# Moving the router's early work into the last attention batch, and the expert weights into other memory regions

### What does this kernel compute?

```python
m = _layernorm(x)                                   # per token
scores = sigmoid(m @ gate_w.T)                      # 16 experts
weights, picks = top_k(scores, 2); weights /= weights.sum()
for each expert e:  y_e = (silu(m @ w1[e].T) * (m @ w3[e].T)) @ w2[e].T
out = x + shared(m) + sum_k weights[k] * y_picks[k]
```

### What was edited?

- `mn` (the normed rows) and `w13` now lie over the query/key weights, `w2e` behind them; the router's small tiles lie over `wkvx`. `w13` is ordered by expert first.
- GpSimd builds the routing constants in slot 6 of the last batch, issues the shared experts' weights in slot 7 and the routed experts' weights ahead of the last division, instead of partly after the drain.
- The rows of batches 0 to 6 are loaded in two pieces during the last batch, straight into `mn`; VectorE takes their statistics in slots 4 and 5 and norms them in place in slot 7 and the first slot of the drain.
- TensorE transposes and gates batches 0 to 6 between the pieces of the drain; the picks of those batches come before the last projection's result is added.
- After the drain only the last batch is left: statistics, norm, transpose, gate. Its ranks and the tile table are computed between the first units of the shared experts (`u` = 2, 4, 6), the table with one tile for each partition and two small matmuls instead of wide VectorE operations.
- `mTl` is computed by GpSimd, the shared result is saved by ScalarE, and GpSimd adds it to a fresh copy of the rows, `x_fin`.
- `xs` gets room for 31 more tiles instead of one after the 16 regions, all cleared.

The memory regions and the clears:

```diff
-        xs = nc.dram_tensor("xs", [NE * REGION + P, D], F32).ap()
+        xs = nc.dram_tensor("xs", [NE * REGION + MAXT * P, D], F32).ap()
-            w13 = sb("w13", [P, KB, 2, EXPERTS, IE], F32R, m)
-            x_all = sb("x_all", [P, NB, D], where=m)
             mn = sb("mn", [P, NB, D], where=m)
+            w13 = sb("w13", [P, EXPERTS, KB, 2, IE], F32R, m)
...
+            w2e = sb("w2e", [P, EXPERTS, 2, D], F32R, m)
...
             for e in range(NE):
                 clear(e)
-            sp.dma_start(xs[NE * REGION:NE * REGION + P], zeros[0:P]).then_inc(sem["zero_copied"], 16)
+            for i in range(3):
+                clear(NE + i)
+            sp.dma_start(xs[(NE + 3) * REGION:NE * REGION + MAXT * P], zeros[0:MAXT * P - 3 * REGION]).then_inc(sem["zero_copied"], 16)
             next_norm(0, slice(2, 3))
...
             next_ctile(NB - 1)
+            sp.wait_ge(sem["kv_mm"], (NB - 1) * UN + 3)
+            sp.dma_start(mn[:, 0:NB - 2], x_v[:, 0:NB - 2]).then_inc(sem["x_all_loaded"], 16)
             store_x3(NB - 2)
             next_add(NB - 1)
-
+            sp.dma_start(mn[:, NB - 2:NB - 1], x_v[:, NB - 2:NB - 1]).then_inc(sem["x_all_loaded"], 16)
             sp.wait_ge(sem["kv_mm"], NB * UN)
-            sp.dma_start(x_all[:, 0:NB - 1], x_v[:, 0:NB - 1]).then_inc(sem["x_all_loaded"], 16)
+            sp.dma_start(gw[:], gate_wT.rearrange("(k p) e -> p k e", p=P)).then_inc(sem["g_loaded"], 16)
+            store_x3(NB - 1)
+            sp.dma_start(x_fin[:], x_v[:]).then_inc(sem["x_fin_loaded"], 16)
```

GpSimd (weights, tables, `mTl`, scatters, sums):

```diff
+            def load_up(k, a, to, frm, loaded):
+                pool.dma_start(w13[:, to, k, a], w13_v[k, :, a, frm]).then_inc(loaded, 16)
+            def load_down(j, to, frm, loaded):
+                pool.dma_start(w2e[0:HB, to, j], w2_v[j, :, frm]).then_inc(loaded, 16)
+            def load_routed():
+                for k in range(KB):
+                    for a in range(2):
+                        load_up(k, a, slice(2, EXPERTS), slice(0, NE), sem["routed_loaded"])
+                for j in range(2):
+                    load_down(j, slice(2, EXPERTS), slice(0, NE), sem["routed_loaded"])
...
-                    if last and s == UN - 1:
-                        pool.wait_ge(sem["kv_mm"], NB * UN)
-                        pool.dma_start(gw[:], gate_wT.rearrange("(k p) e -> p k e", p=P)).then_inc(sem["g_loaded"], 16)
-                        load_up(2, 0)
                     if not (first and s == 0):
                         divide(n - 1, (s - 1) % 2)
+                    if last and s == UN - 2:
+                        pool.wait_ge(sem["kv_mm"], (NB - 1) * UN + 5)
+                        routing_tables()
+                        power(ers[:, 0:NB - 1], evr[:, 0:NB - 1], NB - 1, sem["e_var"], 1, sem["e_rstd"])
+                    if last and s == UN - 1:
+                        pool.wait_ge(sem["kv_mm"], (NB - 1) * UN + 7)
+                        load_shared()
...
             batch(NB - 1, False, True)
-            load_up(2, 1)
-            routing_tables()
+            pool.wait_ge(sem["kv_mm"], NB * UN)
+            load_routed()
             divide(NB * UN - 1, 1)
-            power(ers[:, 0:NB - 1], evr[:, 0:NB - 1], NB - 1, sem["e_var"], 1, sem["e_rstd"])
-            for g in range(2):
-                for k in range(KB):
-                    load_up(g, k)
-            pool.wait_ge(sem["r_mm"], NB * UN)
-            for j in range(2):
-                load_down(j)
+            pool.wait_ge(sem["r_mm"], NB * UN - 1)
+            for b in range(NB - 1):
+                split_batch(b)
             power(ers[:, NB - 1:NB], evr[:, NB - 1:NB], 1, sem["e_var"], 2, sem["e_rstd"])
...
             for b in range(NB - 1):
                 for i in range(2):
                     scatter(b, i)
+            split_batch(NB - 1)
             pool.wait_ge(sem["slots_done"], 2)
             for i in range(2):
                 scatter(NB - 1, i)
```

TensorE around the drain (before: drain, then transposes and gates of all batches, both ranks, then the experts):

```diff
-            for s in range(UN + 3):
+            for s in range(UN):
                 slot((NB - 1) * UN + s, s, NB - 1, False, True)
+            n = NB * UN
+            scores(n - 1, UN - 1)
+            transpose_p(n - 2, UN - 2)
+            out_proj(n - 3, UN - 3, NB - 1)
+            values(n - 2, UN - 2)
...
+            transpose_batch(0)
+            transpose_batch(1)
+            early_gate(0)
+            transpose_batch(2)
+            transpose_p(n - 1, UN - 1)
+            early_gate(1)
+            transpose_batch(3)
+            values(n - 1, UN - 1)
+            out_proj(n - 2, UN - 2, NB - 1)
+            for b in range(4, NB - 1):
+                early_gate(b - 2)
+                transpose_batch(b)
+            early_gate(NB - 3)
+            early_gate(NB - 2)
+            out_proj(n - 1, UN - 1, NB - 1)
             rank_first()
-            rank_last()
+            transpose_batch(NB - 1)
+            pe.wait_ge(sem["mT_hi"], NB)
+            gate(NB - 1, pL[:, 0:NE])
+            pe.wait_ge(sem["g_exp"], 1)
             pe.wait_ge(sem["x3_done"], NB)
-            pe.wait_ge(up_loaded[2], 16 * KB)
-            pe.wait_ge(sem["mT_lo"], NB)
+            pe.wait_ge(sem["shared_loaded"], 16 * 6)
...
                 if u == 2:
-                    pe.wait_ge(sem["down_loaded"], 32)
+                    rank_last()
+                if u == 4:
+                    tile_ends()
+                if u == 6:
+                    tile_rows()
...
                 if u == SHARED:
-                    for g in range(2):
-                        pe.wait_ge(up_loaded[g], 16 * KB)
+                    pe.wait_ge(sem["routed_loaded"], 16 * 6)
```

VectorE around the drain:

```diff
             for s in range(UN + 3):
+                if s == UN:
+                    row_max(NB * UN - 1, UN - 1)
+                    for b in range(4, NB - 1):
+                        expert_norm(b, 0, mn[:, b])
+                    start_quantise(NB * UN - 2, UN - 2)
+                    invert_sum(NB * UN - 1, UN - 1)
+                    finish_quantise(NB * UN - 2, UN - 2)
+                    continue
...
+                if s == UN + 2:
+                    sigmoids(early, 0)
+                    first_pick(early, 0)
+                    second_pick(early, 0)
                 slot((NB - 1) * UN + s, s, NB - 1, False, True)
-                if s == UN:
-                    dve.wait_ge(sem["x_all_loaded"], 16)
-                    expert_stats(early, 0)
-                if s == UN + 1:
-                    expert_norm(early, 0)
+                if s == 4:
+                    dve.wait_ge(sem["x_all_loaded"], 32)
+                    expert_stats(range(0, 4))
+                if s == 5:
+                    then(expert_stats(range(4, NB - 1)))
+                    expert_variances(early)
+                if s == 7:
+                    for b in range(4):
+                        expert_norm(b, 0, mn[:, b])
```

More of the change, by code:

```diff
@@ L145, in build @@
             steps = sb("steps", [P, NB], where=m)
[L146 to L149, removed]
+            nth = sb("nth", [P, 2], where=m)
+            tri = sb("tri", [P, 2, NE], where=m)
+            sb("rest_of_a_chunk", [P, (2560 - 4 * P - 4 * (2 * NE + NB + 2 + 2 * NE)) // 4], where=m)
+            w2e = sb("w2e", [P, EXPERTS, 2, D], F32R, m)
+            mT = sb("mT", [P, NB, KB, P], where=m)
+            choice = sb("choice", [P, 8, NB, NE], where=m)
+            chosen = sb("chosen", [P, NB, NE], BF16, m)
+            gw = sb("gw", [P, KB, NE], where=m)
             tops = sb("tops", [P, 8, NB], where=m)
@@ L514, in routing_tables @@
+            def load_routed():
+                for k in range(KB):
+                    for a in range(2):
+                        load_up(k, a, slice(2, EXPERTS), slice(0, NE), sem["routed_loaded"])
+                for j in range(2):
+                    load_down(j, slice(2, EXPERTS), slice(0, NE), sem["routed_loaded"])
             def routing_tables():
+                small_ints = dict(allow_small_or_imprecise_dtypes=True)
                 pool.memset(below[:], 1.0)
                 pool.memset(ones[:], 1.0)
-                pool.memset(upto[:], 1.0).then_inc(sem["consts_ready"], 1)
@@ L582, in _ @@
                 scatter(NB - 1, i)
-            pool.wait_ge(sem["places_done"], 1)
+            pool.wait_ge(sem["x_fin_loaded"], 16)
+            for b in range(NB):
+                pool.wait_ge(sem["ysh_done"], b + 1)
+                pool.tensor_tensor(x_fin[:, b], x_fin[:, b], ysh[:, b], ALU.add).then_inc(sem["x_sum_done"], 1)
+            pool.wait_ge(sem["picked"], 3)
             for q in range(4):
@@ L819, in transpose_batch, with gate, early_gate @@
                 mm.then_inc(sem["mT_mm"], 1)
-            def gate(b):
+            def gate(b, to):
                 pe.wait_ge(sem["mT_kept"], b + 1)
                 for k in range(KB):
-                    mm = pe.matmul(pG[:, b * NE:(b + 1) * NE], mT[:, b % 2, k], gw[:, k], start=(k == 0), stop=(k == KB - 1))
```

(116 more changed lines are left out.)

161 lines of the change are left out of this document (71 added, 90 removed).

### Where does the old version spend its time?

How to read it: one execution, slowest core, us unless ns; L and a number is a source line. 1 busy time by engine, 2 the same in 40 slices (tenths; PEclk the granted TensorE clock), 3 DMA queues, 4 the chain that set the end, 5 groups by cost and what they waited for, 6 DMA issues and landing times.

```text
span 726.1 us, 13214 instructions
## 1 busy us (share of the span) xinstructions
PE 568.1 (78%) x3539; PEld 490.8 (68%) x3539; DVE 586.4 (81%) x1384; ACT 442.5 (61%) x1848; POOL 344.6 (47%) x368
## 2 busy tenths in 40 slices
PE   3680704479999999999999999999999562999930
PEld 1360503368888888888888888888888461899920
DVE  4899998629988988998989988988888865578833
ACT  2526426358788787777788778778787330355510
POOL 2568465445554555645545545545544526100035
PEclk9895755679999999999999999999999955899975
DMA  8253034599600000000000000000000599224424
GB/s 294 98 194 97 29 93 139 185 304 337 204 1 23 9 7 14 7 7 14 7 14 7 7 17 4 7 14 0 9 16 3 176 298 181 79 81 154 146 87 130
DMA packets 37109, 63.45 MB, mean 87 GB/s; under 512 B 4944, under 2 KB 30528, under 8 KB 36416
## 3 DMA queue, kind: packets, MB, share of 16 engines
q1 hardware_dynamic: 29232, 49.06, 21.0%
q0 software_dynamic: 7840, 13.95, 10.4%
HBM read 47.90 MB, written 27.13 MB: 103 GB/s over the span
## 4 chain that ended last, share of the span: by engine, by line
PE 58%; DVE 22%; DMA 6%; issue 6%; POOL 4%; SPq 1%; ACT 1%; POOLq 0%; DVEq 0%; ACTq 0%
PE bank L776 8%; PE bank L765 7%; PE bank L717 6%; PE bank L729 6%; PE bank L750 6%; PE bank L743 6%; PE bank L869 5%; DMA w2e<-w2T 5%; PE bank L733 3%; PE bank L888 3%; PE bank L757 3%; DVE ym L1404 2%; POOL small L389 1%; DVE yb L1396 1%; POOL yg L534 1%
## 5 line engine op out<-in xcount | busy, mean ns | idle before, releaser
L389 POOL TENSOR_TENSOR small<-small,nhalf 128x2 f32<-128x2 f32 (+2 forms) x153 | 126.6, 839 | 131.0 <-DVE small L1370 106.5
L499 POOL TENSOR_TENSOR prob<-prob,small 128x512 f32<-128x512 f32 x64 | 67.9, 1061 | 96.0 <-DVE small L1390 96.0
L1074 ACT ACTIVATE prob<-bank,small 128x128 f32<-128x128 f32 x256 | 90.4, 370 | 7.4 <-DVE small L1385 6.9
L1065 ACT ACTIVATE qkT<-bank,small 128x512 f32<-128x512 f32 x64 | 49.9, 779 | 46.6 <-PE bank L743 46.6
L776 PE MATMUL bank<-wp_hi,zq 128*128 128x256 f32 x256 | 70.1, 307 | 7.2 <-DVE zq L1408 5.5
L1050 ACT ACTIVATE qn<-bank 128x128 f32<-128x128 f32 x256 | 67.0, 287 | 9.9 <-PE bank L717 9.9
L750 PE MATMUL bank<-qkT 128*128 128x128 f32 x512 | 67.6, 275 | 1.3 <-ACT qkT L1067 1.3
L750 PEld LDWEIGHTS bank<-qkT 128*128 128x128 f32 x512 | 65.0, 192 | 3.2 <-ACT qkT L1067 1.6
L765 PE MATMUL bank<-pTs,vv 128*128 128x256 f32 x256 | 66.2, 381 | 0.7 <-ACT pTs L1081 0.7
L743 PEld LDWEIGHTS bank<-ident,qn 128*128 128x128 f32 x384 | 41.8, 142 | 36.4 <-DVE qn L1376 30.8
L743 PE MATMUL bank<-ident,qn 128*128 128x128 f32 x384 | 54.7, 279 | 14.7 <-issue 9.2
(11 more groups left out here) (238 smaller groups left out, 1675.7 us busy)
## 6 DMA issues: line engine op xcount, KB each, us to landing
w<-w13T POOLq DMA_DIRECT2D x6, 1056.0 KB, 6.8
stage<-w_all SPq DMA_DIRECT2D x12, 512.0 KB, 4.0
stage<-wprojT SPq DMA_DIRECT2D x8, 512.0 KB, 3.5
xt<-xs SPq DMA_DIRECT2D x31, 128.0 KB, 2.1
ye<-ys SPq DMA_DIRECT2D x31, 128.0 KB, 2.0
w2e<-w2T POOLq DMA_DIRECT2D x2, 1584.0 KB, 29.6
wkvx<-w_kvxT SPq DMA_DIRECT2D x1, 2048.0 KB, 8.5
x_tok<-x SPq DMA_DIRECT2D x1, 1024.0 KB, 5.7
```

Of the source, the lines that this page charges most:

```text
L389: pool.tensor_tensor(dst, src, nhalf[:, 0:n], ALU.pow).then_inc(done, 1)
L499: pool.tensor_tensor(prob[:], prob[:], rinv[:, par].unsqueeze(2).to_broadcast([P, 4, P]), ALU.mult).then_inc(sem["p_done"], 1)
L1065: copy(qkT[:, 0:4], pTq[:, :].rearrange("p (h n) -> p h n", n=P), ACT.Identity, scale=qla[:, v, 0:1], bias=qla[:, v, 1:2])
L1074: mm = copy(prob[:, h], pS[:, h * P:(h + 1) * P], ACT.Exp, bias=nmx[:, s % 2, h:h + 1], accum_out=rsum[:, s % 2, h:h + 1])
```

### How fast was the old version?

| what | us |
|---|---|
| median of three runs | 730.94 (727.55 to 731.63) |
| the profiled execution's own time | 727.89 |
| span of the profiled execution | 726.1 |
| PE busy in the span | 568.1 (78%) |
| DVE busy | 586.4 (81%) |
| ACT busy | 442.5 (61%) |
| POOL busy | 344.6 (47%) |

### What happened to the run time?

New time over old: 0.9909, so faster.

The kernel after takes 724.83 us (median, 721.27 to 725.65) against 730.94 us before: a ratio of 0.9909, with a 95% interval of 0.9881 to 0.9936. That is 6.1 us faster, where 15 to 16 us were forecast.

The account below looks back on a forecast made before the run. The prediction took the post-drain chain (down-weight wait, step-by-step router) as the bound: 23 us won, less up to 5 us of stall and perhaps 3 us in the last batch, net 15 to 16 us; 715 us, range 703 to 725.

Parts of the forecast that it names:

- about 3: Last batch's scatters into `xs`: begin near 591 us, 16 x 1.27 = 20 us, then about 3 us to land; rows at 614 us.
- The weights taken off the chain: Before the shared experts: the wait for down weights until 617.4 us goes, so they start near 592 us, 25 us earlier.
- the way to a slower kernel: Routed weights in 704-byte runs take far over 33.8 us, first routed tile no earlier than 640 us: 739 us; slower 0.04.
- The drain taken as unchanged: End of the last batch: drain ends at 583.6 us; then about 8 us of statistics, transpose and gate before the shared experts.
- another 3 us: Inside the last batch: statistics, norms and twelve GpSimd weight DMA issues ahead of the last division cost perhaps 3 us.
- The shared stage mis-sized: Shared experts on TensorE ahead of the routed ones: last 23.2 us (617.4 to 640.7), to 615 us.
- The clears: Clearing `xs` grows from 16 to nearly 20 one-megabyte pieces; x_norm lands near 208 us, stalling VectorE up to 5 us.
- The tail: From the first routed matmul to the end: tiles, gathers and stores stay as they are.

### Why was the prediction wrong?

Forecast were 715 us and a gain of 15 to 16 us; measured were 724.83 us and 6.1 us. The direction was right, the size was not, and the time lies just inside the upper bound of 725.

Times from here on are counted from the store of batch 6's rows near the end of the attention loop (536.12 us into the profiled execution before, 541.77 us after), where nothing else is said.

**The main cause.** The first routed unit came at 94.2 us: 10.3 us earlier than before (104.5 us), where some 24 us were forecast (640.7 to 617 us in the trace before, which is 80.9 us on this count). What held it was TensorE's own work. The forecast had the shared experts start at 592 us (55.9 us on this count), which took the end of the drain (the three attention slots without new projections) as unchanged, and it had them last 23.2 us. They started at 65.6 us, 9.7 us later, and took 28.6 us, 5.4 us longer. TensorE was busy for 27.14 of these 28.64 us and went on to the first rows without a wait. The late start came from the drain: its last sum came at 59.9 us and not at 46.1 us as before, 13.8 us later.

Close behind stood a second limit that the forecast did not have. It had the scatters begin at 591 us (54.9 us) and the rows complete at 614 us (77.9 us); they began at 63.9 us, and the rows were there at 89.9 us. Of these 12 us, 9.0 are the later first scatter; the rest is the landing of the last one, 4.87 us where "about 3" were forecast, and the time until the load was issued. A load of 1 MB into `x_fin`, which the change adds, was issued by SyncE at 622.49 us of the trace and ran beside these last scatters; its part is not shown. But an earlier drain alone would have won nothing, because the transfers of the routed experts' weights then hold the scatters back. Four kernels show it:

| first routed unit, us after the store (median time) | all routed weights loaded | half of the routed down weights left out |
|---|---|---|
| last division behind the weight issues (the kernel after) | 94.2 (724.83) | 91.8 (720.19) |
| last division ahead of the routed weights | 94.4 (729.12) | 86.5 (715.52) |

With the division moved alone, the shared experts started 4.4 us earlier and the scatters were issued 4.4 us earlier, but the last scatter took 8.79 us to land, the rows came only 0.5 us earlier, and TensorE stood idle for 4.00 us until they came. (The traces of these two kernels end 182.4 and 182.0 us after the store; why the timed runs of the first lie 4 us higher stays open.) With half of the down weights left out alone, 1.5 of the 2.4 us are an earlier start of the shared experts, as GpSimd had one issue less ahead of the division; TensorE did not wait for rows with or without it. Only with both was the first routed unit clearly earlier. Two more kernels with the early division agree: with the old order of `w13`, whose transfers write long runs, the rows were there at 85.9 us and not 89.4, and the time was 722.6 us; with all weights issued behind the division, so the routed ones 4.4 us later, the last scatter took 16.79 us to land, the rows came at 94.6 us, and the time was 734.66 us. So the mechanism left out is that scatters and weights get in each other's way; in the kernel after TensorE did not wait for it yet, but it takes the place of the late drain as soon as that is mended.

How much of this is the order in GpSimd's queue, and how much the work that the DMA engines still had, stays open. A store of 128 KB that SyncE issued on its own queue while the weights were under way took 20.3 us to land, where the same store took 1.73 us a batch earlier, so the order in one queue is not all of it. The Trainium skill says, in "DMA: Bandwidth & Descriptors" under "Two DMAs through the same engine are not ordered", that descriptors of one queue on one engine start in order; scatters that landed 16.79 us after their issue, behind weights of the same queue, would fit that, but with the slow store no run here shows that it is the reason.

**The weights taken off the chain.** Right as far as the old wait goes, the one for the down weights ahead of the shared experts: it no longer shows. But the weights themselves were hardly earlier: the last of the routed ones landed at 80.9 us, and of the weights before at 81.3 us. The new layout made the same bytes dearer for the queue (15,552 packets and not 7,840), so the forecast treated as free what had become the longest piece of work beside TensorE. The forecast did name these runs of 704 bytes, as the way to a slower kernel; with the last division ahead they cost some 4 us (45.9 us from the first routed weight's issue to the rows with the old order, 50.1 with the new one), not the whole gain.

**The drain taken as unchanged.** This is the step that failed first. The forecast put the start of the shared experts at the old end of the drain, 583.6 us of the trace, and 8 us for the last batch's part of the router. That part took 5.6 us (601.7 to 607.35 us of the trace after), less than said. The drain itself ended 13.8 us later, counted from the store. Some 3 us of it had been lost before the drain: the query and key transposes of the last slot started at 572.69 us of the trace and not at 564.09, 8.6 us later, of which 5.65 were there at the store already; between lie the statistics on VectorE and the routing tables on GpSimd. About 6 us were the last division behind the weight issues, forecast as part of "another 3 us": twelve issues took 11.75 us, and the division started 6 us after its input was ready. With the division ahead of the routed weights alone the sum came 4.4 us earlier. Another 4 us were the picks ahead of the sum; with the sum put ahead of them it came 4.0 us earlier, but the scatters came 1.4 us later and the time was no better (726.03 us). The Trainium skill, in "DMA: Bandwidth & Descriptors" under "Anatomy of one DMA — SWDGE (gpsimd) path", calls descriptor generation small and variable; here one issue, whatever part of it is that work, kept GpSimd for 0.7 to 1.3 us, and the measurement decides.

**The shared stage mis-sized.** The 23.2 us of the forecast are 617.4 to 640.7 us of the trace before, read as all 16 shared units. But the trace before has the first shared matmul at 603.3 us; two units had done their first product before the wait. After, all 16 take 28.6 us (607.35 to 635.99 us of the trace), the first of them at a granted clock of 0.50, the lower level of 1.2 GHz, after TensorE had stood nearly idle (0.53 us busy from 600 to 605 us).

**The clears.** The forecast was that the larger clears of `xs` hold up the load of batch 2's rows, and VectorE with it. The mechanism was right and the size was off: that load landed after 40.4 us and not 30.8, and VectorE waited 1.2 us for it, not up to 5.

**The tail.** Forecast as unchanged; from the last expert matmul to the end it took 30.7 us before and 32.2 after.

### What carries over to other kernels?

Work that is moved into a full stretch moves the end of that stretch: here statistics, routing tables, picks and twelve DMA issues went into it, the drain ended 13.8 us later, and the stage behind it could not start before. Before work is moved ahead of a wait, also list what else is being transferred then: here 8.6 MB of weights were under way, and an earlier router only made its scatters wait longer. A time that is alike in several variants does not show one cause; look in each trace for the engine that really stands idle, and for what (TensorE waited 4.00 us for rows in one variant and not at all in the kernel after). Two limits that meet have to be moved together: at the first routed unit the earlier division alone won nothing, fewer weights alone 2.4 us, both together 7.7 us. A DMA issued from an engine that also computes takes that engine's time, so put the issues behind the operation that others wait for, but only if the transfers have time to spare.

### What did the runs show of the hardware?

- The last of 16 scatters, of 128 rows each, took 2.4 us to land in the kernel before, 4.87 us in the kernel after, 8.79 us with the last division ahead of the routed weights and 16.79 us with all weights issued behind it. In the last two cases weights were still under way when it was issued: they landed 2.1 and 11.8 us after that.
- A transfer on another queue was held as well: in the kernel after a 128 KB store from SyncE took 20.3 us to land beside the routed weights, and 1.73 us a batch earlier without them.
- Software-queue transfers of the up weights that write runs of 704 bytes went at 292 GB/s with a DMA share of 2.23 in a stretch of 20 us; the same weights in long runs at 383 GB/s with 1.01 in a stretch of 15 us. The down weights, written as 1 KB runs to 88 partitions, held 139 to 146 GB/s in both.
- One GpSimd issue took 0.57 us for 1408 KB in long runs (2.27 us for four) and 1.2 us in runs of 704 bytes (4.73 us for four).
